# A graph, LSTM and attention kernel: the mixed part cut to its head, all other LSTM tiles ahead of it, the attention last

### What is the reference?

```python
h = relu(einsum('ts,bsh->bth', adj, x @ Wg0 + bg0))
h = relu(einsum('ts,bsh->bth', adj, h @ Wg1 + bg1))
for p in range(1, 5):                       # windows of p nodes
    nw = T // p
    wins = h[:, :nw * p, :].reshape(B * nw, p, H)
    last = lstm_last(Wih[p - 1], Whh[p - 1], bih[p - 1], bhh[p - 1], wins)
    h = h.at[:, arange(nw) * p + p - 1, :].set(last.reshape(B, nw, H))
x1 = layernorm(x + h)
q, k, v = split(x1 @ W)                     # 4 heads of 32
attn = softmax(q @ k.T / sqrt(32) + mask)   # mask: adj == 0
out = layernorm(x1 + attn @ v)
```

### What does the change do?

The list of LSTM steps is written out anew. All steps of p = 2 and p = 3 and those of the first two tiles of p = 4 come in one list without attention, in two lanes with banks of their own; at its start tiles of p = 3 run beside tiles of p = 2. Only the last two tiles of p = 4 (8 steps) are mixed, with slots -10 to -1, which are the preparation of the first groups. Slots 0 to 67 run alone. Within a group the preparation is spread over more slots: the sum of the halves in the slot 10 ahead of the group's first, its transpose and the residual 9 ahead, the moments 8, the inverse deviation 7, the shift 6, the normalisation 5, the transpose of the normalised rows 4, its low half 3, K 2, Q 1 ahead, and V 1 behind. The weighted sum of a graph is finished by DVE in the slot of its matmuls (before: one slot later). Outside the LSTM each slot has PE transpose the probabilities, then weigh, then score, then do the group's product; the group's product, the probabilities and the weighed values have one bank each (before, from slot 40 on: two each). Rings of three buffers for Q, V, K and the output become rings of two.

```diff
-    units = [in_turn(tile_steps(2, 0, 0), tile_steps(2, 1, 1)), in_turn(tile_steps(3, 0, 0), tile_steps(3, 1, 1))]
-    for q in range(QUARTERS - 1):
-        units.append(in_turn(tile_steps(2, 2 * q + 2, 0) + tile_steps(2, 2 * q + 3, 0), tile_steps(4, q, 1)))
-        units.append(in_turn(tile_steps(3, 2 * q + 2, 0), tile_steps(3, 2 * q + 3, 1)))
-    units.append(tile_steps(4, QUARTERS - 1, 0))
-    FIRST_MIXED = 3
-
-    steps, unit_steps, step_done = [], [], {}
+    PLAIN = [(2, 0, 0), (2, 1, 1), (2, 0, 0), (2, 1, 1), (2, 2, 0), (3, 0, 1), (2, 2, 0), (3, 0, 1),
+             (3, 1, 0), (3, 0, 1), (3, 1, 0), (2, 3, 1), (3, 1, 0), (2, 3, 1),
+             (2, 4, 0), (4, 0, 1), (2, 4, 0), (4, 0, 1), (2, 5, 0), (4, 0, 1), (2, 5, 0), (4, 0, 1)]
+    PLAIN += [(3, 2, 0), (3, 3, 1)] * 3 + [(2, 6, 0), (4, 1, 1)] * 2 + [(2, 7, 0), (4, 1, 1)] * 2
+    PLAIN += [(3, 4, 0), (3, 5, 1)] * 3 + [(3, 6, 0), (3, 7, 1)] * 3
+    MIXED = [[(4, 2, 0), (4, 3, 1)] * 4]
+
+    steps, step_done = [], {}
     forgets = 0
     lane_done = {s.lane: s.done for s in p1_steps}
     bank_count = {(GATES_LOW, gate): 0 for gate in LATER_STEP}
     bank_count.update({(GATES_HIGH, gate): NG for gate in FIRST_STEP})
     bank_count[GATES_HIGH, GATE_F] = 0
...
+    for p, tile, lane in PLAIN + [entry for stretch in MIXED for entry in stretch]:
+        k = sum((p, tile, n) in step_done for n in range(p))
+        done = NG + len(steps) + 1
+        forgets += k > 0
+        s = Step(p, tile, k, lane, tile * TILE_GRAPHS[p] * T, done, forgets)
+        s.at = GATES_LOW if lane == 1 and len(steps) < len(PLAIN) else GATES_HIGH
...
-    FIRST_SLOT, LAST_SLOT = -2 * GB, GB * (NG + 2) - 1
-    FULL_BANKS_FROM = 40
-    MIXED_SLOTS = ((3, 5, -8, 8), (5, 7, 8, 24), (7, 9, 24, 38))
-    for u0, u1, n0, n1 in MIXED_SLOTS:
-        group = [s for u in range(u0, u1) for s in unit_steps[u]]
-        weights = [COLS[s.p] * (3 if s.first else 8) for s in group]
-        given, past = n0, 0
-        for s, weight in zip(group, weights):
+    QUARTER_GROUPS = NG // QUARTERS
+
+
+
+    HEAD = 10
+    FIRST_SLOT, LAST_SLOT = -HEAD, B + 4
+    given, at = FIRST_SLOT, len(PLAIN)
+    for stretch, upto in zip(MIXED, (0,)):
+        halves = []
+        for s in steps[at:at + len(stretch)]:
+            halves += [(s, 3 * COLS[s.p])] if s.first else [(s, 4 * COLS[s.p]), (s, 4 * COLS[s.p])]
+        n0, total, past = given, sum(weight for _, weight in halves), 0
+        for s, weight in halves:
             past += weight
-            upto = n0 + (2 * past * (n1 - n0) + sum(weights)) // (2 * sum(weights))
-            s.slots = list(range(given, upto))
-            given = upto
-    ALONE_FROM = MIXED_SLOTS[-1][3]
+            here = n0 + (2 * past * (upto - n0) + total) // (2 * total)
+            assert given <= here <= given + 1
+            s.slots.append(given if here > given else None)
+            given = here
+        at += len(stretch)
+    ALONE_FROM = given
+    FULL_BANKS_FROM = ALONE_FROM + 1
...
-        def group_bank(n):
-            return 4 * (n % 2) if full_banks(n) else 0
-
-        def probt_bank(j):
-            return 5 + 2 * (j % 2) if full_banks(j + 2) else 0
-
-        def weighed_bank(j):
-            return 6 if full_banks(j + 3) and j % 2 else 1
+        def probt_bank(n):
+            return 5 if full_banks(n) else GROUP
+
+        def ht_halves(n):
+
+            if full_banks(n):
+                return bank[:, 4].rearrange("p (n c) -> p n c", n=2)
+            return bank[:, SCORES:SCORES + 2, 2 * T:BANK]
...
+        def at_slot(n, shift):
+
+            g = (n + shift) // GB
+            return g if (n + shift) % GB == 0 and 0 <= g < NG else None
...
-            def attention_slot(n):
-                g, b = n // GB, n % GB
-                if b == 0 and group(g + 2):
-                    if (g + 2) % (NG // QUARTERS) == 0:
-                        pool.wait_ge(state_lo_made, QUARTER_DONE[(g + 2) // (NG // QUARTERS)])
-                    need(pool, ht_made, g + 2)
+            def weighed_sum(n):
+                j = n - 4
+                if graph(j):
+                    r, b = j // GB % 3, j % GB
+                    if b == 0:
+                        need(pool, out_made, min(j // GB - 2, NG - 2))
+                    pool.wait_ge(attended_made, j + 1)
+                    nc.gpsimd.tensor_tensor(y[:, r, of(b)], attended[:, j % 2], x1[:, r, of(b)], ALU.add).then_inc(y_made, 1)
+
+            def slot_part(n):
+                g = at_slot(n, 3)
+                if g is not None:
+                    pool.wait_ge(x1t_hi_made, g + 1)
+                    need(pool, q_made, g)
                     alone(pool)
-                    cols = slice((g + 2) * GC, (g + 3) * GC)
+                    nc.gpsimd.tensor_tensor(x1t_lo[:], x1_t[:, g % 2], x1t_hi[:].bitcast(F32),
+                                            ALU.subtract).then_inc(x1t_lo_made, 1)
+                g = at_slot(n, 7)
+                if g is not None:
+                    inverse_deviation(0, g + 1)
+                g = at_slot(n, 10)
+                if g is not None:
+                    if g % QUARTER_GROUPS == 0:
+                        pool.wait_ge(state_lo_made, QUARTER_DONE[g // QUARTER_GROUPS])
+                    need(pool, ht_made, g)
+                    alone(pool)
+                    cols = slice(g * GC, (g + 1) * GC)
                     nc.gpsimd.tensor_tensor(graphs_together(h_sum), graphs_apart(seq_hi[:, cols].bitcast(F32)),
                                             graphs_apart(seq_lo[:, cols].bitcast(F32)), ALU.add).then_inc(hsum_made, 1)
-                if b == 1 and group(g + 1):
-                    pool.wait_ge(x1t_hi_made, g + 2)
-                    need(pool, q_made, g + 1)
+                g = at_slot(n, 5)
+                if g is not None:
+                    pool.wait_ge(shift_made[0], g + 1)
+                    need(pool, x1t_made, g - 2)
+                    need(pool, y_made, GB * (g - 2))
                     alone(pool)
-                    nc.gpsimd.tensor_tensor(x1t_lo[:], x1_t[:, (g + 1) % 2], x1t_hi[:].bitcast(F32),
-                                            ALU.subtract).then_inc(x1t_lo_made, 1)
-                if b == 1 and group(g - 2):
-                    inverse_deviation(1, g - 1)
-                if b == 2 and group(g + 2):
-                    inverse_deviation(0, g + 3)
-                if b == 3 and group(g + 2):
-                    pool.wait_ge(shift_made[0], g + 3)
-                    need(pool, x1t_made, g)
-                    if g >= 1:
-                        pool.wait_ge(y_made, GB * g - 1)
+                    normalize(0, x1[:, g % 3], x_res[:, g % 2], x1_made)
+                g = at_slot(n, -10)
+                if g is not None:
+                    inverse_deviation(1, g + 1)
+                g = at_slot(n, -12)
+                if g is not None and g < NG - 2:
+                    pool.wait_ge(shift_made[1], g + 1)
+                    need(pool, stored[g % 2], stores_before(g))
                     alone(pool)
-                    normalize(0, x1[:, (g + 2) % 3], x_res[:, g % 2], None, range(GB - 1))
-                if graph(n - 4):
-                    j = n - 4
-                    pool.wait_ge(attended_made, j + 1)
-                    nc.gpsimd.tensor_tensor(y[:, j // GB % 3, of(b)], attended[:, b % 2],
-                                            x1[:, j // GB % 3, of(b)], ALU.add).then_inc(y_made, 1)
-                if b == 2 and group(g - 2):
-                    pool.wait_ge(shift_made[1], g - 1)
-                    need(pool, stored[(g - 2) % 3], stores_before(g))
-                    alone(pool)
-                    normalize(1, out_tile[:, (g - 2) % 3], y[:, (g - 2) % 3], out_made,
-                              LAST_SHARE if g >= NG else range(GB))
-                if b == 3 and group(g + 2):
-                    if g >= 1:
-                        pool.wait_ge(y_made, GB * g)
-                    alone(pool)
-                    normalize(0, x1[:, (g + 2) % 3], x_res[:, g % 2], x1_made, range(GB - 1, GB))
+                    normalize(1, out_tile[:, g % 2], y[:, g % 3], out_made)
...
+            def transposed_out(n):
+                j = n - 2
...
-            for n in range(ALONE_FROM, LAST_SLOT + 1):
-                exponential(n - 1)
-                group_out(n)
+            for n in range(ALONE_FROM, LAST_SLOT):
+                group_out(n - 1)
+                transposed_out(n)
                 if n == ALONE_FROM:
                     tanh_of_cell(steps[-1])
-                transposed_out(n - 2)
+                exponential(n - 1)
 
...
+            def early_part(n):
+                g = at_slot(n, 8)
+                if g is not None:
+                    moments_of(0, x_res[:, g % 2], g + 1)
+                g = at_slot(n, 3)
+                if g is not None:
+                    dve.wait_ge(x1t_out, g + 1)
+                    need(dve, q_made, g)
```

(166 more changed lines are left out.)

333 lines of the change are left out of this document (152 added, 181 removed).

### What does the profiler show before the change?

The page is one execution under the profiler, slowest core; times in us unless marked ns, Lnnn a source line. Parts: engine busy times, 40 slices in busy tenths (PEclk is TensorE's granted clock), DMA queues, the critical chain, the costliest instruction groups (busy, mean ns, idle before and its releaser), DMA issues.

```text
span 648.9 us, 9545 instructions
## 1 busy us (share of the span) xinstructions
PE 550.2 (85%) x3012; PEld 445.4 (69%) x3012; DVE 384.9 (59%) x933; ACT 360.1 (55%) x764; POOL 295.9 (46%) x395
## 2 busy tenths in 40 slices
PE   6999996778996886798888988988977886888894
PEld 4888884577876764586776765767766664666684
DVE  2566688545565454644867554757735454765576
ACT  2677775545554352645665644655634645655573
POOL 0355568533232443423454536356443435655545
PEclk9999999878897787988999988999977987988898
DMA  6311101000000010101010101010110101111111
GB/s 180 96 51 49 33 2 33 0 1 0 1 1 2 0 33 0 33 2 33 1 50 15 36 5 46 12 38 18 34 49 1 48 1 50 50 50 49 34 34 49
DMA packets 33026, 19.76 MB, mean 30 GB/s; under 512 B 1969, under 2 KB 30929, under 8 KB 32977
## 3 DMA queue, kind: packets, MB, share of 16 engines
q1 hardware_dynamic: 32480, 18.82, 10.4%
q10 hardware_dynamic: 496, 0.34, 0.3%
HBM read 10.76 MB, written 4.19 MB: 23 GB/s over the span
## 4 chain that ended last, share of the span: by engine, by line
PE 51%; DVE 16%; POOL 13%; issue 10%; ACT 7%; DMA 1%; SPq 0%; DVEq 0%; POOLq 0%; ACTq 0%
PE bank L802 9%; PE bank L806 7%; PE bank L810 6%; PE bank L807 6%; ACT lstm L524 5%; PE bank L982 5%; PE bank L947 4%; DVE lstm L667 3%; POOL shared L449 3%; PE bank L970 3%; DVE lstm L655 3%; POOL rstd L445 2%; DVE shared L739 2%; PE bank L875 2%; POOL state_lo L410 2%
## 5 line engine op out<-in xcount | busy, mean ns | idle before, releaser
L524 ACT ACTIVATE lstm<-bank,gate_bias 128x512 f32<-128x512 f32 (+1 forms) x252 | 144.3, 638 | 64.1 <-PE bank L835 48.5
L806 PE MATMUL bank<-seq_hi,wih_hi 128*128 128x512 f32 (+1 forms) x252 | 110.6, 439 | 14.7 <-POOL seq_lo L410 8.9
L410 POOL TENSOR_TENSOR state_lo<-lstm,state_hi 128x512 fp32r<-128x512 f32 (+1 forms) x36 | 41.7, 1158 | 145.8 <-DVE state_hi L672 145.8
L410 POOL TENSOR_TENSOR seq_lo<-lstm,seq_hi 128x512 fp32r<-128x512 f32 (+1 forms) x36 | 44.1, 1225 | 137.5 <-DVE seq_hi L672 137.5
L810 PE MATMUL bank<-seq_lo,wih_hi 128*128 128x512 f32 (+1 forms) x252 | 99.4, 395 | 2.3 <-POOL seq_lo L434 2.3
L807 PE MATMUL bank<-seq_hi,wih_lo 128*128 128x512 f32 (+1 forms) x252 | 99.1, 393 | 0.0
L595 ACT ACTIVATE shared<-bank 128x512 f32<-128x512 f32 x64 | 38.1, 596 | 92.8 <-PE bank L970 92.7
L982 PEld LDWEIGHTS bank<-shared 128*128 128x128 f32 x512 | 68.9, 208 | 27.4 <-issue 26.9
L982 PE MATMUL bank<-shared 128*128 128x64 f32 x512 | 71.7, 288 | 18.7 <-DVE shared L732 18.4
L564 ACT ACTIVATE shared<-shared,neg_max 128x128 f32<-128x128 f32 x256 | 81.7, 399 | 9.8 <-DVE neg_max L743 9.8
L655 DVE SCALAR_TENSOR_TENSOR lstm<-lstm 128x512 f32<-128x512 f32 (+1 forms) x72 | 55.5, 771 | 38.7 <-ACT lstm L524 37.9
(11 more groups left out here) (92 smaller groups left out, 997.4 us busy)
## 6 DMA issues: line engine op xcount, KB each, us to landing
shared<-in_x SPq DMA_DIRECT2D x32, 256.0 KB, 3.0
shared<-shared SPq DMA_DIRECT2D x64, 64.0 KB, 2.0
out_x<-shared SPq DMA_DIRECT2D x16, 256.0 KB, 2.2
shared<-in_L_gnn_Wih SPq DMA_DIRECT2D x1, 768.0 KB, 5.0
shared<-in_L_gnn_Whh SPq DMA_DIRECT2D x1, 768.0 KB, 6.8
shared<-in_L_gnn_Wih SPq DMA_DIRECT2D x1, 256.0 KB, 3.0
wqkv<-in_L_gnn_W ACTq DMA_DIRECT2D x1, 192.0 KB, 4.6
w<-in_L_gnn_Wg ACTq DMA_DIRECT2D x1, 64.0 KB, 2.3
```

Source lines behind the costliest of these rows:

```text
L410: nc.gpsimd.tensor_tensor(lo, shaped(gates[:, s.lane, GATE_I], s.p), hi.bitcast(F32), ALU.subtract).then_inc(state_lo_made, 1)
L524: nc.scalar.activation(gates[:, s.lane, gate, 0:COLS[s.p]], bank[:, s.at + gate, 0:COLS[s.p]], ACT.Tanh, bias=gate_bias[:, n:n + 1], scale ...
L806: nc.tensor.matmul(dst, hi, x_hi, start=start, stop=False)
```

### How long did it take before?

| | before |
|---|---|
| median of 3 runs | 648.49 us (647.88 to 652.89) |
| profiled execution | 651.66 us |
| its span | 648.9 us |
| PE (matmul) busy | 550.2 us (85%) |
| DVE (VectorE) busy | 384.9 us (59%) |
| ACT (ScalarE) busy | 360.1 us (55%) |
| POOL (GpSimd) busy | 295.9 us (46%) |
| mean granted TensorE clock | 0.912 |
| chain that ended last, by engine | PE 51%, DVE 16%, POOL 13%, issue 10%, ACT 7%, DMA 1% |

### What was expected?

With the waiting chain off the path, PE was to bound attention slots at about 3.5 us. 110 us before the plain steps, 210 plain, 47 mixed, 10 head, 224 graphs and 10 tail gave 611, taken as 609 us (588 to 633, 8 in 10).

### Faster or slower?

New time over old: 0.888, so faster.

The changed kernel takes 578.49 us (median of 4 runs, 576.05 to 581.23), beside 650.69 us for the kernel before in the same session: a ratio of 0.888 with a 95% interval of 0.880 to 0.896. It is 72 us faster; 609 us was predicted, and the range of 588 to 633 us did not hold the time. (The 648.49 us of the table before is the median of three of these four runs of the kernel before.) Some executions come out over 1.5% above the fastest of their kernel; the medians here include them and the ratios, reckoned for themselves, do not, so a ratio is not the quotient of the medians shown (it differs from it by up to 0.008).

What follows compares the result with a forecast made beforehand.

Steps and rivals of the forecast that it cites:

- A loop bounds the attention alone, from the moments over POOL's normalisation to PE's transposes.: Attention alone, kernel before: a chain of waits once per four graphs, not an engine, binds; 16.4 us apart, 4.1 a graph.
- The change spreads that chain over ten slots, so that it leaves the path.: Attention alone, changed kernel: the chain of waits no longer binds, and PE should bound a slot at about 3.5 us.
- A graph alone costs 3.5 us of PE.: Attention alone after the change: 64 graphs at 3.5 us of PE each make 224 us.
- less if its clock rises: Attention alone: PE's slot would take less than about 3.5 us at a higher clock; no size given.
- The mixing hides little, and undoing it costs little.: Mixed window before: 344 us, 174 of them LSTM, leaves 3.6 us a slot, so little attention is hidden.
- 725 matmuls at 0.29 us make 210 us.: Plain LSTM steps without attention, which start running at 110 us: their matmuls take 210 us.
- The mixed 162 matmuls and the head (the ten slots that prepare the first groups) take 57 us.: Mixed LSTM steps: 47 us for the matmuls, with about 10 for the head put between them.
- The tail is 10 us.: End of the kernel, after the graphs: about 10 us, where it was 13.30 before.
- The sum: Whole kernel: start, plain steps, mixed steps with head, graphs alone and tail add to 611 us, taken as 609.
- The single banks make a new loop, 654 us.: Attention slots: a PE, ACT and DVE loop keeps 4.17 us a graph, 267 us in all; slower by over 1%: 0.06.

### Why was the prediction wrong, and what made the kernel faster?

The main cause is the order in which each engine takes the attention's parts and the LSTM's parts. With the LSTM list, nearly all of the mixing and the close preparation of a group put back into the changed kernel, it took 596.0 us beside 647.4 for the kernel before: 51 of the 69 us between 647.4 and the changed kernel's 578.5 (in the first session the kernel before took 650.7, hence 72 us there). So list, mixing and preparation are not what makes these 51 us; what is left is the new orders, with three smaller things that were not tried apart: the single PSUM banks for a slot's products, the shorter rings of buffers, and the placing of a step's slots by half steps. That order by itself does it is shown in part. In the last 24 graphs, one move in POOL's queue of the kernel before won 12.9 of the 17.9 us that the change wins there. In the long stretch ahead of them, from the 113th gate activation to the 40th graph's mask, a move in POOL's and one in DVE's queue together won 10.7 us (348.7 to 338.0), where the orders with their banks won 37.9 (to 310.8).

The mixing that the change takes out is no part of the gain: with 34 LSTM steps mixed again the kernel took 580.7 us, beside 578.5.

The prediction step by step:

- *A loop bounds the attention alone, from the moments over POOL's normalisation to PE's transposes.* Right. PE waited up to 2.4 us a group for POOL, 10.8 us in the last 24 graphs. The prediction's 16.4 us from one group's transposes to the next's were that loop.
- *The change spreads that chain over ten slots, so that it leaves the path.* This is the reason that failed. With the old distances put back the kernel took 581.5 us, and the last 24 graphs 76.7 us beside 73.8. What had to leave the path was inside POOL's queue: four pieces of another group's output, 1.74 us (four sevenths of a run of seven that took 3.04), stood between the inverse deviation and the normalisation. Moving just those in the kernel before took it from 647.9 to 634.8 us, and its last 24 graphs from 91.7 to 78.8. The chain's rows showed them: the piece named "POOL shared L449 x6" held output pieces too, which the line alone can't tell.
- *A graph alone costs 3.5 us of PE.* This is the term that was mis-sized and, at 27 us, most of the miss: 64 graphs took 197 us (from the mask of the first at 362.2 to that of the last at 559.6 us, 3.13 us each over 63 steps) and not 224. PE's work was read at the clock that this stage had in the kernel before, 80.69 us for the last 24 graphs at 0.83; at the 1.00 that came, the same matmuls are busy for 69.19 us, 2.9 a graph. Scaling by the clock would have come near: 80.69 x 0.83 = 67 us. The prediction said "less if its clock rises" and put no number to it.
- *The mixing hides little, and undoing it costs little.* The second half was right (580.7 us with it). The first was read from 3.6 us a slot that were left over in the mixed window, and took these for the attention's price. They held waits: 44.8 us in which attention parts stood at the head of PE's queue, ahead of matmuls of the LSTM (one of these waits, at 397.7 to 400.2 us, shows them ready; for the others that is not shown). The stretch from the 113th gate activation to the 40th graph's mask, nearly the same work in both kernels, fell by 51.7 us (348.7 to 297.0), 32.2 of idle time and 19.5 of busy time at a higher clock. Of the 51.7 us the prediction's prices give about half: 599 matmuls at 0.29, 10 for the head and 40 graphs at 3.5 are 324 us beside the 348.7 of before and the 297.0 measured.
- *725 matmuls at 0.29 us make 210 us.* About right: from 110 us to the first gate activation of the mixed steps at 311 us it is 201, or 0.28 each.
- *The mixed 162 matmuls and the head (the ten slots that prepare the first groups) take 57 us.* 51 us (311 to the first mask at 362). With the head taken out of those steps the kernel took 591.4 us, so hiding it is worth 13.
- *The tail is 10 us.* It is 15.7 us.
- The sum, 110 + 201 + 51 + 197 + 16 = 575 us, is the span. Of the 36 us between it and the predicted 611, 27 are the price of a graph alone.
- *The single banks make a new loop, 654 us.* It did not happen: after, no wait of PE in the last 24 graphs is longer than 1.5 us. The waits that are left there are mostly for the transfers of K, 2.7 us in three waits. The 4.17 us a graph of this way does not come out of the prediction's rows either, where transposes 16.4 us apart make 4.1; with that the time would be 649 us.

The granted clock joins the two parts of the gain. In the last 24 graphs PE idles 12% of the time before, and the clock is 0.83; 8.5% with only the output pieces moved, and it is 0.94; 6% after, and it is 1.00. A granted clock of 0.83 is a mean of stretches at 1.2 and at 2.4 GHz: between 563 and 565 us of the kernel before it is 0.98, and four transposes take 0.66 us; between 579 and 581 us, right behind a wait of 2.41 us, it is 0.50, and the same four take 1.12 us. So a wait is paid twice, once as idle time and once more as slower matmuls beside it: of the 17.9 us won there, 6.4 are idle time (11.0 to 4.6 us) and 11.5 are busy time (80.69 to 69.19). The Trainium skill's page "TensorE: Matmul & The Clock Gate", section "What's actually happening", has this as a rule: the default state is throttled, and activity releases the throttle. The three windows here agree with it in direction. The idle share alone does not fix the clock: with the close preparation put back PE idles 5.9% of these graphs' time, no more than after, and the clock is 0.96.

That a part at the head of a queue holds up everything behind it is plain in the kernel before at 395.8 to 400.2 us: POOL waited 1.37 us for the LSTM's state and normalised behind it, and PE idled 2.56 us at that group's transposes, with the step's own matmuls behind them, whose inputs were there from 397.72 us on. The Trainium skill's "Perfetto Trace Analysis", section "Tensor Engine Instruction (MATMUL, LD_WEIGHTS)", calls the queues of ACT, DVE and GpSimd strict FIFO; POOL's pieces there agree.

What stays open: which of the new orders makes most of the 38 us in the long stretch. Moving only DVE's weighed values in the kernel before made it slower (655.3 us): 15.9 us of waits at the weighing matmuls turned into 11.8 more at the transposes of the normalised rows, and though PE idled 2.4 us less in the stretch it was busy 5.4 us longer, at a clock of 0.89 and not 0.91. Putting only PE's group product last from slot 40 on did nothing (650.9 beside 647.9); these two with POOL's move took 640.6 us, with the 10.7 us won in the long stretch and 2.9 lost in the last 24 graphs. The orders work together: where ACT and DVE finish the LSTM's step ahead of the slot's parts, and where PE places the slot's parts between the state's matmuls, was changed at once and was not tried apart. Nor were the single banks, the shorter rings and the half steps tried apart, but nothing in the traces speaks for the banks and rings as a gain.

The new orders also have a price where slots are mixed, which the times alone don't show: with list, mixing and preparation put back, PE waited 23.4 us in the long stretch at the transposes of the probabilities, until ACT had copied the group's product out of the bank that the two share in mixed slots; with only the 34 steps mixed again it was 14.1 us. In the changed kernel, where most slots run alone with a bank for each, PE waited 0.5 us for ACT at these transposes in the long stretch. Fewer such waits can be one part of the rest of the gain, the 13 to 17 us that the list and the layout of the mixing make; this was not split, and is not shown. The old list also ends with a tile in one lane by itself.

### What carries over to other kernels?

Where work of two kinds is interleaved, look first at what stands at the head of each engine's queue while it idles, and whether ready work stands behind it: here the new orders, with their banks and rings, were worth 51 us, and un-mixing in the new order 2. When a loop over several engines binds, list every piece of each engine's queue inside the loop and ask to which group it belongs; a piece of another group in it (1.74 us here) is cheap to move, and it alone gave 13 us. After each move look for where the wait went: two of the three single moves here won nothing, since another wait took the place of the first. And when a wait is about to go, price the engine's work at full clock, not at the clock that the wait had lowered.

### What was not expected of the hardware?

- A few microseconds of idle time go with a good deal of granted clock: in the stretch of the last 24 graphs PE idled 4.6 us and the clock was 1.00 after the change; 6.7 us and 0.94 with only the output pieces moved in the kernel before; 11.0 us and 0.83 in the kernel before; but 4.5 us and 0.96 with the close preparation put back.
- POOL's power of a 128x4 tile, the inverse deviation, takes 1.02 us, more than twice its normalisation of 128x128 (0.45 us), and it lies in the loop.
- Moving PE's group product behind a slot's scores, transposes and weighing made the transfers of K (four of 64 KB a group, 2.0 us to landing) late for the scores: with this move alone 9.1 us of waits between 540 and 640 us, and 8.6 us in the last 24 graphs with the moves of POOL and DVE beside it, where the kernel before had 0.2 us.
